# Three sum tables in place of four in the third layer of a graph network

### Which function is being tuned?

```python
# third layer: edge_row = src, edge_col = dst
support = x @ W                                        # (6250, 256)
gathered = support[edge_col] * edge_weight[:, None]
out = segment_sum(gathered, edge_row, 6250) + b        # rows are not sorted by src
x = layernorm(x + out)
# fourth layer, its start
xn = layernorm(x)
q, k, v = xn @ Wq + bq, xn @ Wk + bk, xn @ Wv + bv
```

### Which lines change?

The scatters go round three tables instead of four: scatter number s goes to table s mod 3 and waits for scatter s - 3. Three groups of four now make a turn of the pattern, so the GpSimd loop is written over turns of twelve groups (48 scatters), with four groups left over at the end. The node stage loads three tables for each pair and adds them in two adds of 512 columns. The fourth table, and the zeros written to it by ScalarE's queue at the start, go away.

```diff
+TABLES = 3
-    k.gcn = [dram(f"gcn{a}", (NP, D)) for a in range(GROUP)]
+    k.gcn = [dram(f"gcn{a}", (NP, D)) for a in range(TABLES)]
 # gcn_edges, gpsimd
-            for it in passes(pool, PASSES):
-                for q in range(RING):
-                    g = it * RING + q
-                    b = q % 2
-                    pool.wait_ge(update_ready, g + 1 + 2)
-                    pool.wait_ge(target_ready, g + 1)
-                    for a in range(GROUP):
-                        wait_if_any(pool, scattered[a], g * 16)
-                        pool.sem_inc(passed, 1)
-                        pool.indirect_dma_start(k.gcn[a],
...
+            TURN = RING * TABLES
+
+            def scatter_group(turn, n):
+                g, q = turn * TURN + n, n % RING
+                pool.wait_ge(update_ready, g + 1 + 2)
+                pool.wait_ge(target_ready, g + 1)
+                for a in range(GROUP):
+                    to, before_it = (n * GROUP + a) % TABLES, (n * GROUP + a) // TABLES
+                    wait_if_any(pool, scattered[to], (turn * (TURN * GROUP // TABLES) + before_it) * 16)
+                    pool.sem_inc(passed, 1)
+                    pool.indirect_dma_start(k.gcn[to],
+                                            bass.IndirectOffsetOnAxis(ap=target[q][:, a:a + 1], axis=0),
+                                            update[q][:, a, :], None, compute_op=ALU.add
+                                            ).then_inc(scattered[to], 16)
+
+            TURNS = PASSES * RING // TURN
+            for turn in passes(pool, TURNS):
+                for n in range(TURN):
+                    scatter_group(turn, n)
+            for n in range(PASSES * RING - TURNS * TURN):
+                scatter_group(TURNS, n)
 # gcn_nodes
-        sums = [sb(f"n3_sums{b}", [P, GROUP, 2, D]) for b in B]
+        sums = [sb(f"n3_sums{b}", [P, TABLES, 2, D]) for b in B]
-                for a in range(GROUP):
+                for a in range(TABLES):
                     sp.dma_start(sums[b][:, a], pair(k.gcn[a], m)).then_inc(landed[b], 16)
-                dve.wait_ge(landed[b], (it + 1) * (16 * GROUP))
-                both = lambda a: sums[b][:, a:a + 2].rearrange("p a t d -> p (a t d)")
-                ch.then(dve.tensor_tensor(both(0), both(0), both(2), ALU.add))
-                ch.then(dve.tensor_tensor(flat(y[b]), flat(y[b]), flat(sums[b][:, 1]), ALU.add))
+                dve.wait_ge(landed[b], (it + 1) * (16 * TABLES))
+                for a in range(1, TABLES):
+                    ch.then(dve.tensor_tensor(flat(y[b]), flat(y[b]), flat(sums[b][:, a]), ALU.add))
```

More of the change, by code:

```diff
@@ L1548, in gcn_edges @@
         srow_landed = [sem(f"c_srow_landed{q}") for q in range(RING)]
-        scattered = [sem(f"c_scattered{a}") for a in range(GROUP)]
+        scattered = [sem(f"c_scattered{a}") for a in range(TABLES)]
         setup, chain, passed = sem("c_setup"), sem("c_chain"), sem("c_passed")
@@ L1657, in _ @@
             pool.sem_inc(passed, (RING - 1) * GROUP)
-            for it in passes(pool, PASSES):
-                for q in range(RING):
-                    g = it * RING + q
-                    b = q % 2
-                    pool.wait_ge(update_ready, g + 1 + 2)
-                    pool.wait_ge(target_ready, g + 1)
-                    for a in range(GROUP):
-                        wait_if_any(pool, scattered[a], g * 16)
-                        pool.sem_inc(passed, 1)
-                        pool.indirect_dma_start(k.gcn[a],
-                                                bass.IndirectOffsetOnAxis(ap=target[q][:, a:a + 1], axis=0),
-                                                update[q][:, a, :], None, compute_op=ALU.add
-                                                ).then_inc(scattered[a], 16)
-            for a in range(GROUP):
-                pool.wait_ge(scattered[a], 16 * PASSES * RING)
+            TURN = RING * TABLES
[18 more added lines that the diff above has]
+            for a in range(TABLES):
+                pool.wait_ge(scattered[a], 16 * ((STEPS - a + TABLES - 1) // TABLES))
 def gcn_nodes(nc, k, gamma, beta, wq, wk, wv, bqkv):
```

### What does the profiler show before the change?

The page is one execution under the profiler, slowest core; times in us unless marked ns, Lnnn a source line. Parts: engine busy times, 40 slices in busy tenths (PEclk is TensorE's granted clock), DMA queues, the critical chain, the costliest instruction groups (busy, mean ns, idle before and its releaser), DMA issues. The chain is left out here.

```text
span 6566.8 us, 97234 instructions
## 1 busy us (share of the span) xinstructions
PE 4460.9 (68%) x17620; PEld 3408.6 (52%) x17621; DVE 4223.0 (64%) x10350; ACT 2825.7 (43%) x7829; POOL 4180.4 (64%) x3730
## 2 busy tenths in 40 slices
PE   7476667705555557755655655647788888888899
PEld 5244444403334435644444444436666766666688
DVE  4477777786666666744444444446788888888454
ACT  0134444453333332422222222223688888887443
POOL 1677777517777772288888888841777777776110
PEclk9677777757777778977777777779888888988899
DMA  6444545346666662277777777764766666665110
GB/s 207 125 131 129 130 130 131 92 135 206 200 203 200 200 202 68 73 103 104 105 104 103 104 102 104 104 154 171 205 186 192 190 186 188 192 190 157 39 31 29
DMA packets 644440, 920.30 MB, mean 140 GB/s; under 512 B 92783, under 2 KB 500943, under 8 KB 644272
## 3 DMA queue, kind: packets, MB, share of 16 engines
q0 software_dynamic: 277808, 587.53, 39.9%
q1 hardware_dynamic: 347024, 311.25, 16.6%
q10 hardware_dynamic: 19440, 19.79, 0.9%
HBM read 742.43 MB, written 175.77 MB: 140 GB/s over the span
## 5 line engine op out<-in xcount | busy, mean ns | idle before, releaser
L1667 POOL DMA_INDIRECT gcn<-c_update,c_target x832 | 1322.3, 1589 | 276.4 <-issue 224.4
L2043 POOL DMA_INDIRECT s_rows<-kv,s_idx x832 | 800.5, 962 | 399.9 <-issue 209.0
L1306 PE MATMUL psum<-g_rows,g_onehot 128*128 x1664 | 618.7, 535 | 602.7 <-ACT g_rows L1221 495.5
L662 POOL DMA_INDIRECT e_rows<-hrow,e_idx x832 | 820.8, 987 | 253.4 <-issue 237.0
L1198 POOL DMA_INDIRECT g_rows<-x,g_idx x784 | 786.0, 1002 | 249.2 <-issue 223.7
L1306 PEld LDWEIGHTS psum<-g_rows,g_onehot 128*128 128x128 f32 x1664 | 419.2, 266 | 802.3 <-issue 726.6
L1615 PE MATMUL psum<-c_same,c_onehot 128*128 128x128 f32 x1664 | 362.6, 386 | 646.6 <-DVEq L1593 646.6
L1615 PEld LDWEIGHTS psum<-c_same,c_onehot 128*128 128x128 f32 x1664 | 308.4, 277 | 749.9 <-DVEq L1593 430.2
L725 PE MATMUL psum<-e_rows,e_onehot 128*128 128x265 f32 x1664 | 606.3, 524 | 133.1 <-DVE acc L819 71.2
L1625 PE MATMUL psum<-support,c_mix 128*128 x1664 | 602.1, 528 | 0.0
L2098 ACT ACTIVATE s_rows<-s_rows 128x32 f32<-128x32 f32 x2496 | 549.3, 306 | 2.3
(11 more groups left out here) (358 smaller groups left out, 9159.9 us busy)
## 6 DMA issues: line engine op xcount, KB each, us to landing
g_attr<-in_edge_attr SPq DMA_DIRECT2D x196, 512.0 KB
c_srow<-rows_src SPq DMA_DIRECT2D x208, 256.0 KB
e_drow<-rows_dloc SPq DMA_DIRECT2D x208, 128.0 KB
s_drow<-rows_dloc SPq DMA_DIRECT2D x208, 128.0 KB
s_feat<-in_edge_feat SPq DMA_DIRECT2D x832, 32.0 KB
n_sums<-gcn SPq DMA_DIRECT2D x100, 256.0 KB
e_rows<-hrow,e_idx POOLq DMA_INDIRECT x832
gcn<-c_update,c_target POOLq DMA_INDIRECT x832
```

The lines of the kernel that those rows point to most:

```text
L662: pool.indirect_dma_start(rows[u][:, s, 0:D + H], None, k.hrow, bass.IndirectOffsetOnAxis(ap=idx[u][:, s:s + 1], axis=0)).then_inc(gathere ...
L1306: pe.matmul(k.psum[:, s, 0:D], onehot[q % 2][:, s, :], rows[:, bass.ds(m[q % 2 * GROUP + s], 1), :].rearrange("p o d -> p (o d)"), start=T ...
L1667: pool.indirect_dma_start(k.gcn[a], bass.IndirectOffsetOnAxis(ap=target[q][:, a:a + 1], axis=0), update[q][:, a, :], None, compute_op=ALU. ...
L2043: pool.indirect_dma_start(rows[at.u][:, st, 0:2 * D], None, k.kv, bass.IndirectOffsetOnAxis(ap=idx[at.u][:, st:st + 1], axis=0)).then_inc( ...
```

### What were the times without the change?

| what | value |
|---|---|
| median of three runs | 6552.12 us |
| the profiled execution: its time, its span | 6568.6 us, 6566.8 us |
| first and last scatter of the third layer begin at | 2772.3 us, 4346.1 us |
| stretch 2700 to 4340 us: GpSimd, TensorE, VectorE busy | 1329.31, 963.67, 696.55 us of 1640 |
| the same stretch: DMA busy share, moved | 0.72, 101 GB/s |
| first and last load of the tables in the node stage begin at | 4358.1 us, 4524.3 us |
| the node stage's adds for one pair, at 4444.77 and 4446.02 us | 1.22 us (128x1024), 0.69 us (128x512) |
| granted TensorE clock, the whole run | 0.795 |

### What did the forecast say?

GpSimd's scatter issues were taken to set the pace of the third layer's edge stage. The sum 6552 + 12 - 10 = 6554 us was put a little lower, at 6552 us (no change), range 6535 to 6620.

### Faster or slower?

Slower: a run takes 0.65% more time than it did.

The kernel became slower: the median is 6606.0 us (6583.85 to 6609.79, 9 runs) against 6557.38 us (6550.48 to 6568.33, 10 runs) for the kernel before, timed beside it. The ratio is 1.0065, with a 95% interval of 1.0054 to 1.0077, so by it about 43 us were lost. The profiled execution took 6614.53 us, its span is 6612.7 us, 45.9 us more than before.

A forecast was written before the change was run, and what follows sets the result against it.

The forecast's parts named there:

- What bounds the stage: Third layer's edge stage: GpSimd sets the pace with 832 scatters of 1.59 us, 0.3 us between them, 1599 us.
- The landing: Third layer's edge stage: two scatters, read from VectorE's release, landed within 3.85 and 2.41 us of their issue's end.
- The leeway of the third slot: Edge stage, three tables: 0.2 to 1.6 us left; one scatter in ten waits 0.15 us, 12 us lost.
- the way to the other side: Edge stage: longer landings or waits needing early clearing, 0.2 us per scatter, 166 us, 6710 us; slower given 0.37.
- The node stage: Node stage: one wide add becomes one of 0.69 us; 2 us back at each of five pass changes, 10 us.

### Why was the prediction wrong?

**What was lost.** The scatters' stage lost 56 us, 38 by stalled and 18 by longer issues of GpSimd, and the node stage behind it gave 11 us back. The stalls came because with three tables the fourth scatter of a group must wait for the first, whose landing is slowed by a 256 KB load that shares the DMA engines with it. Landing and the start of the waiting issue together need 3.43 + 0.71 = 4.14 us at the median, while the third slot gives 0.30 + 1.85 + 1.85 = 4.00 us. That is shown by two kernels that send every scatter to 128 fixed rows of three tables: without the load the landing took 2.27 us in place of 3.40, 7 issues stalled in place of 143, and the scatters took 1545.5 us in place of 1631.0.

**What bounds the stage: right.** GpSimd's issues of 1.55 us and 0.30 us between them were said to set the pace. With four tables none of the 832 issues but the first of the stage waited longer than 0.31 us. The shape of the longer loop has no part in the loss: four tables with that loop had no stall and took 0.9992 times the time of the kernel before.

**The landing: right, as far as it was read.** Two scatters had been read to land within 3.85 and 2.41 us of the end of their issue; over the whole stage the median was 3.37 us before and 3.43 us after. All these are of one scatter in a group, the fourth before and the first after, and in both kernels it is the one with the load beside it; by their packets the third and, after the change, the fourth landed in 1.9 us. So a slow landing came in nearly every group, where the prediction had let one scatter in ten wait.

**The leeway of the third slot: this step failed.** The prediction took the difference between the landing and the start of the issue three slots on, 0.2 to 1.6 us, as free, and put 12 us on the assumption that one scatter in ten waits 0.15 us. But a released issue does not begin at once. After the change it began 0.71 us after VectorE's release from the same landing (median of 204 groups), and a kernel with two tables, where every scatter waits for the last but one, showed the same: a pair of scatters took 4.64 us, with 0.8 us in it that neither issue nor landing fills. Less that time, the leeway read was -0.5 to 0.9 us. Measured: 154 stalls of 0.25 us on average, 38 us. That an issue might need its wait cleared well ahead had been named as the way to the other side, at 0.2 us for each of the 832 scatters; it took hold of about one in five.

**A cost that was not in the sum: 18 us.** GpSimd's own busy time rose from 1322.3 to 1340.5 us. An issue takes longer than its 1.55 us where VectorE's one-hot, itself 0.69 us long, has begun up to about 0.5 us before it: by what is left of the one-hot less about 0.1 us, so 1.91 us where the one-hot is 0.21 us ahead and 2.04 us where it is 0.05 to 0.1 us ahead. With four tables 73 issues were longer than 1.7 us. With three, one landing releases both: the target write 0.71 us before the issue, the one-hot 0.50 us after it, so 0.21 us ahead of the issue, group after group; 144 issues were longer than 1.7 us. Only in the first group of a pass does VectorE come to the one-hot later, 0.19 us after the issue begins, and there the issue keeps its 1.55 us. A pause of two short VectorE operations cut the long issues to 41 and GpSimd's busy time to 1311.1 us; the stalls grew by 16 us at the same time, and the scatters took 1615.6 us.

The Trainium skill, page "SBUF — State Buffer", section "Who interferes with whom", says that a VectorE instruction with two inputs in SBUF contends with a GpSimd instruction that reads SBUF, and that the one to issue first goes ahead. The traces agree: the one-hot reads two tiles, and the issue is 0.35 us longer when it comes 0.21 us after the one-hot and no longer when it comes first.

**The node stage: right in size, in part by luck.** Two adds of 0.69 us took the place of 1.22 and 0.69, and 10 us were forecast, 2 us at each of five changes of pass; 250.5 - 239.3 = 11 us came. But there are four changes of pass, and TensorE's waits there fell from 24.7 to 19.0 us, by 5.7 us in all. Another 3.0 us came ahead of the first projection, which began 34.2 us after the last scatter in place of 37.1, and the rest within the passes.

The sum as measured is 38 + 18 - 11 = +45 us, beside 46 us between the two profiles and 43 us by the timed ratio of 1.0065. The forecast was 12 - 10 = +2. Outside these stages the two profiles differ by +7.5 us ahead of the first scatter and -5.9 us behind the node stage; what made these is not shown, and that they nearly cancel is luck.

### What carries over to other kernels?

A ring of buffers has room only if the landing and the start of the released issue both fit into its slots; read how far ahead of its issue each wait is cleared, and count what a released issue needs (0.7 us here) as taken. Look at what other transfers run beside the one that is waited for: one load of 0.96 us per group used up the leeway of one scatter in four. And where one event releases two engines, check what they do at that moment, as they will now meet every time.

### What did the runs show of the hardware?

- A scatter that adds 128 rows of 1 KB landed 2.27 us after the end of its issue when alone with its like, and 3.40 us with a 256 KB load beside it, both read at VectorE's release, 0.42 us after the last packet. The rows' addresses, random or fixed, made no difference (3.43 and 3.40 us). The Trainium skill, page "DMA: Bandwidth & Descriptors", section "Queues, rings and completion order", has each DMA engine go round the queues that have work, a packet at a time; the traces agree: with the load on the other queue the scatter's packets are spread over 2.14 us in place of 1.28, 0.86 us more, beside the 0.96 us that the load takes.
- From VectorE's release to the start of the GpSimd issue released by the same landing it took 0.71 us or more in four of the kernels, whose waits held GpSimd up (0.64 us in one group of two of them), while issues that found their wait cleared in time followed each other at 0.30 us.
- The issue of an indirect DMA that adds 128 rows takes 1.55 us, and 1.91 us when VectorE's one-hot, which reads two tiles for 0.69 us, has begun 0.21 us before it.
